# Routed rows evicted by ScalarE, and a new order of work on the way into the second attention

### What is the reference?

```
x = x + tanh(g_xattn[0]) * attention0(layernorm(x), ctx)
x = x + tanh(g_ffn[0])   * (swiglu_shared(h) + swiglu_expert[argmax](h * score)),  h = layernorm(x)
x = x + tanh(g_xattn[1]) * attention1(layernorm(x), ctx, bias, key mask)
x = x + tanh(g_ffn[1])   * sum_k v[k] * (relu(h (wi + A_k B_k)) wo),               h = layernorm(x)
```

### What does the change do?

The eviction of the routed rows moves from DVE to ACT, behind the tanh two tiles further on, and PE's down matmuls get one skew (j-3) to the end. PE's adapter product moves ahead of the second half of the V projection. Of the 27 fillers that stood between the V projection and the transposes of the first piece, 17 stay. On DVE `normalise` of pieces 0 and 1 moves between the `bn_stats` and the `bn_aggr` of the next piece, and `mean_rstd` of pieces 2 and 3 move ahead. The third and fourth piece's normalisation, transposes, eviction, Q projection and `q_evac` each come one pair sooner.

```diff
 # ACT, attention(1), pair n
                         exp(layer, n - 1, 1)
+                    if n == 1 and layer == 1:
+                        xnT_evac_half(2, 1)
...
                         q_evac(1)
+                        normalise(2, 3)
...
-                    if n == 2 and layer == 1:
-                        xnT_evac_half(2, 1)
-                    if n == 1:
-                        normalise(2 * layer, 2)
+                    if n == 1 and layer == 0:
+                        normalise(0, 2)
...
-                    if n == 1:
-                        normalise(2 * layer, 3)
+                    if n == 1 and layer == 0:
+                        normalise(0, 3)
 # ACT, routed rows
-            for j in range(SLOT_TILES + 1):
+            for j in range(SLOT_TILES + 3):
...
+                if j >= 3:
+                    w = j - 3
+                    act.wait_ge(s_y, w + 1)
+                    act.activation(ys[:, w, :], bank[6 + w % 2][:, 0:D], ACT.Copy).then_inc(s_ys, 1)
 # ACT, entry
-            for a in (0, 1):
-                normalise(2, a)
-                if a == 1:
-                    act.wait_ge(s_rh, SLOT_TILES)
-                    for n in range(POURED):
-                        score_evac(1, n)
-                xnT_evac(2, a)
-                if a == 0:
-                    q_evac(0)
+            normalise(2, 0)
+            xnT_evac(2, 0)
+            normalise(2, 1)
+            q_evac(0)
+            normalise(2, 2)
+            act.wait_ge(s_rh, SLOT_TILES)
+            for n in range(POURED):
+                score_evac(1, n)
+            xnT_evac(2, 1)
 # DVE, stats
-            def stats(q, a):
+            def stats(q, a, between=None):
...
                 link(ins)
+                if between:
+                    between()
 # DVE, attention, pair n
-                    if n == 3:
+                    if n == 3 - layer:
                         q_evac(layer, 2, 2)
...
+                    if n == 0 and layer == 1:
+                        mean_rstd(2, 3)
                     if n == 1:
                         for a in (2, 3):
                             if layer == 0:
                                 normalise(0, a)
-                            else:
-                                mean_rstd(2, a)
 # DVE, routed rows
-            def routed_rows(w):
-                dve.wait_ge(s_y, w + 1)
-                dve.tensor_copy(ys[:, w, :], bank[6 + w % 2][:, 0:D]).then_inc(s_ys, 1)
...
-                if j >= 2 and j != SLOT_TILES - 1:
-                    routed_rows(j - 2)
 # DVE, entry
-            for a in (0, 1):
-                residual2(a)
-            normalise(2, 0)
-            residual2(2)
-            normalise(2, 1)
+            residual2(0)
+            residual2(1, lambda: normalise(2, 0))
+            residual2(2, lambda: normalise(2, 1))
             residual2(3)
+            mean_rstd(2, 2)
             attention(1, relu_first)
 # PE, attention(1), pair n
-                    if n == 2 and layer == 1:
-                        xn_transpose(2, 2)
-                        xn_transpose(2, 3)
...
-                    if n == 0 and layer == 1:
-                        keep_warm(AV_BANK[0], 3)
...
+                    if n == 1 and layer == 1:
+                        q_proj(1, 2, 2)
                     if n >= 0:
                         transposes(layer, n, 0)
-                    if n == 2 and layer == 1:
-                        q_proj(1, 2, 2)
+                    if n == 0 and layer == 1:
+                        xn_transpose(2, 2)
+                        xn_transpose(2, 3)
 # PE, routed rows
-                if 3 <= j < SLOT_TILES:
+                if j >= 3:
                     routed_down(j - 3)
-                if j >= SLOT_TILES - 1:
-                    routed_down(j - 2)
 # PE, entry
-            for c in range(CH):
-                v_proj(1, c)
-                keep_warm(5, 4)
-
+            v_proj(1, 0)
             pe.wait_ge(d_lora, 16)
             mm(bank[4][:, :], lor[:, 0:D], lor[:, D:D + F1]).then_inc(s_wl, 1)
+            keep_warm(5, 4)
+            v_proj(1, 1)
+            keep_warm(5, 4)
             pe.wait_ge(s_ys, SLOT_TILES)
-            keep_warm(6, 8)
+            keep_warm(6, 3)
...
-            keep_warm(6, 4)
-            pe.wait_ge(s_res, RES_X2 + 1)
-            keep_warm(6, 5)
+            keep_warm(6, 3)
             pe.wait_ge(s_pow, stat_count(2, 0))
-            keep_warm(6, 2)
+            keep_warm(6, 3)
             xn_transpose(2, 0)
```

More of the change, by code:

```diff
@@ L684, in _ @@
                     act.activation(xsT[:, j % 2, :], bank[j % 2][:, 0:P], ACT.Copy).then_inc(s_xsT, 1)
-                if j >= 1:
+                if 1 <= j <= SLOT_TILES:
                     w = j - 1
@@ L1018, in _ @@
                 shared_out(c)
-            def routed_rows(w):
-                dve.wait_ge(s_y, w + 1)
-                dve.tensor_copy(ys[:, w, :], bank[6 + w % 2][:, 0:D]).then_inc(s_ys, 1)
-            for j in range(SLOT_TILES + 2):
-                if j == SLOT_TILES - 1:
-                    routed_rows(j - 2)
[L1026 to L1034, removed]
+            for j in range(SLOT_TILES):
+                g = bank[2 + j % 2]
+                dve.wait_ge(s_rt, j + 1)
+                link(dve.scalar_tensor_tensor(out=gac[:, j % 2, 0:F], in0=tnh[:, j % 2, 0:F], scalar=1.0,
+                                              in1=g[:, 0:F], op0=ALU.add, op1=ALU.mult))
+                if j >= 3:
+                    dve.wait_ge(s_y, j - 2)
+                dve.scalar_tensor_tensor(out=hrT[:, j % 3, :], in0=gac[:, j % 2, 0:F], scalar=0.5,
+                                         in1=g[:, F:2 * F], op0=ALU.mult, op1=ALU.mult).then_inc(s_rh, 1)
                 if j == 1:
@@ L1045, in _, with residual2 @@
             dve.tensor_tensor(weff, bank[4][:, :], wf1[:, 0:F1], ALU.add).then_inc(s_we, 1)
-            def residual2(a):
+            def residual2(a, between=None):
                 dve.wait_ge(d_yg[a], 16 if a else 32)
@@ L1052, in residual2 @@
                 dve.wait_ge(s_res, RES_X2 + a + 1)
-                stats(2, a)
-            for a in (0, 1):
-                residual2(a)
-            normalise(2, 0)
-            residual2(2)
-            normalise(2, 1)
+                stats(2, a, between)
+            residual2(0)
+            residual2(1, lambda: normalise(2, 0))
+            residual2(2, lambda: normalise(2, 1))
             residual2(3)
+            mean_rstd(2, 2)
             attention(1, relu_first)
```

### Where does the old version spend its time?

The page is one execution under the profiler, slowest core; times in us unless marked ns, Lnnn a source line. Parts: engine busy times, 40 slices in busy tenths (PEclk is TensorE's granted clock), DMA queues, the critical chain, the costliest instruction groups (busy, mean ns, idle before and its releaser), DMA issues.

```text
span 162.1 us, 4288 instructions
## 1 busy us (share of the span) xinstructions
PE 146.2 (90%) x1569; PEld 99.5 (61%) x1569; DVE 113.3 (70%) x325; ACT 89.5 (55%) x194; POOL 80.4 (50%) x98
## 2 busy tenths in 40 slices
PE   7679899998998997899997999799899889989993
PEld 2146457776854465899996645236577667434792
DVE  0489988899378895496775159489499995638471
ACT  3178978887455350344441331569577597668420
POOL 7296974681546779017766605177576631110000
DMA  4999999985411113545410040000000000000013
GB/s 133 297 418 407 295 275 274 272 178 128 84 16 27 52 50 83 129 83 100 92 37 15 4 129 0 0 2 4 0 4 2 4 0 4 0 0 0 0 39 91
DMA packets 21077, 15.11 MB, mean 93 GB/s; under 512 B 4773, under 2 KB 19623, under 8 KB 20802
## 3 DMA queue, kind: packets, MB, share of 16 engines
q1 hardware_dynamic: 19746, 13.26, 31.9%
q0 software_dynamic: 736, 1.07, 2.2%
q10 hardware_dynamic: 576, 0.53, 1.0%
HBM read 7.87 MB, written 6.91 MB: 91 GB/s over the span
## 4 chain that ended last, share of the span: by engine, by line
PE 54%; DVE 18%; ACT 13%; issue 9%; DMA 3%; POOL 1%; POOLq 0%; SPq 0%; DVEq 0%; ACTq 0%
PE bank L1084 24%; PE pair L1084 22%; PE bank L1177 4%; DMA xr<-x_in 3%; ACT big L590 3%; ACT Pe L585 2%; DVE Sa L797 2%; DVE Sa L774 2%; ACT xn L488 2%; DVE big L978 1%; POOL rstd L339 1%; DVE st L732 1%; PE bank L1134 1%; DVE Sx L956 1%; ACT Vx L522 1%
## 5 line engine op out<-in xcount | busy, mean ns | idle before, releaser
L365 POOL TENSOR_TENSOR Sx<-Sa,mx 128x512 f32<-128x512 f32 x21 | 22.0, 1048 | 15.8 <-ACT Pe L585 7.1
L339 POOL TENSOR_TENSOR rstd<-ve,nhalf 128x2 f32<-128x2 f32 x16 | 11.6, 724 | 26.9 <-DVE ve L738 26.7
L585 ACT ACTIVATE Pe<-Sx 128x512 f32<-128x512 f32 x32 | 19.7, 631 | 2.7 <-POOL Sx L365 1.8
L447 POOL DMA_INDIRECT routed_rows<-big x15 | 14.7, 980 | 12.7 <-DVE big L1021 8.1
L590 ACT ACTIVATE big<-bank 128x512 f32<-128x512 f32 x32 | 18.1, 595 | 4.7 <-PE bank L1177 4.6
L1177 PE MATMUL bank<-cst,Pe 128*128 128x128 f32 x128 | 18.5, 280 | 1.4 <-ACT Pe L585 1.2
L1177 PEld LDWEIGHTS bank<-cst,Pe 128*128 128x128 f32 x128 | 13.9, 140 | 6.9 <-ACT Pe L585 3.7
L1084 PEld LDWEIGHTS bank<-Vx,big 128*64 128x64 f32 x448 | 14.2, 138 | 5.3 <-ACT big L590 5.3
L1084 PE MATMUL bank<-Vx,big 128*64 128x18 f32 x448 | 15.6, 212 | 1.8 <-ACT big L590 1.7
L488 ACT ACTIVATE xn<-xr,nmr,rstd 128x128 f32<-128x128 f32 x22 | 9.9, 486 | 7.3 <-DVE nmr L744 7.1
L1084 PE MATMUL pair<-Kx,QT 32*64 32x256 f32 x256 | 12.6, 399 | 0.8 <-DVE Sa L797 0.6
(11 more groups left out here) (178 smaller groups left out, 314.6 us busy)
## 6 DMA issues: line engine op xcount, KB each, us to landing
sorted_rows<-empty SPq DMA_DIRECT2D x1, 4752.0 KB, 27.5
wgu<-rgu SPq DMA_DIRECT2D x1, 2048.0 KB, 14.1
wdn<-rdn SPq DMA_DIRECT2D x1, 1024.0 KB, 16.2
big<-sorted_rows SPq DMA_DIRECT2D x15, 66.0 KB, 2.0
ctxT<-ctx_in SPq DMA_DIRECT2D x2, 256.0 KB, 4.5
xr<-x_in SPq DMA_DIRECT2D x2, 256.0 KB, 5.9
wf<-ffn SPq DMA_DIRECT2D x1, 512.0 KB, 5.8
Kx<-KT SPq DMA_DIRECT2D x16, 32.0 KB
```

The source lines that it names most:

```text
L339: pool.tensor_tensor(rstd[:, w], ve[:, w], nhalf[:, w], ALU.pow).then_inc(s_pow, 1)
L365: pool.tensor_tensor(Sx[:, hh, :].rearrange("p (h k) -> p h k", h=HH), Sa[:, (2, n % 2)[hh], :].rearrange("p (h k) -> p h k", h=HH), last_ ...
L447: pool.indirect_dma_start(out=y_dram, out_offset=bass.IndirectOffsetOnAxis(ap=XS.bitcast(U32)[:, j, D:D + 1], axis=0), in_=ys[:, j, :], in ...
L585: act.activation(Pe[:, u % 3, :], Sx[:, hh, :], ACT.Exp).then_inc(s_exp, 1)
```

### What were the times without the change?

| | |
|---|---|
| median of 3 runs | 164.35 us |
| the profiled execution, its own time | 164.05 us |
| its span in the profile | 162.1 us |
| busy: PE, DVE, ACT, POOL | 146.2, 113.3, 89.5, 80.4 us |

### What was expected?

PE's list was taken to bound the entry, DVE what follows. At pair 4 the terms -2.1, -0.2, -2.35 and +0.5 gave -4.15, 0.2 given back: about -4.0, 160.35 us as a median, range 159.2 to 162.3.

### Faster or slower?

Change in run time: -1.5%.

The changed kernel takes 162.16 us (median of four executions, 161.52 to 162.26), the kernel before 164.39 us (four, 164.25 to 164.76): a ratio of 0.985 [0.982, 0.988]. It is faster by 2.2 us, where 4.0 were forecast. The execution profiled after the change took 162.26 us with a span of 160.4.

What follows compares the result with a forecast made beforehand.

Steps and rivals of the forecast that it cites:

- The bound of the entry: Entry of the second attention: PE's own list is the bound, the LayerNorm beside it has slack; DVE hardly waits from 118.63.
- The routed rows: Routed loop: 0.2 us from the removed DVE copy, 0.52 from the last gate product; PE's list behind starts 0.72 sooner.
- rival (e): ACT becomes the bound of the routed loop (162 to 164, 3%), or no entry gain reaches pair 4 (164.35, 2%).
- the first residual starts at 94.66 for 95.64: DVE's entry: sooner scatters bring the read-back at 92.35 for 93.33 and the first residual with it; bounds -0.5 and -1.0.
- only changes places: PE's entry: moving the adapter product was given no gain or cost of its own.
- rival (b): The read-back doesn't come sooner: first residual stays at 95.64, 1.0 us of the gain is lost (161.3, 9%).
- The fillers: PE's entry: ten fewer give -2.25 us, first transposes at 98.1 for 101.09; fillers end last by about 0.2, chains meet.
- ACT's order: ACT's entry: the third piece's two rows ahead of the score eviction cost 0.87 us, leaving -2.1 instead of -2.97.
- The third piece: Its Q eviction: DVE waits 0.5 us there for 2.35 before; bounds 0 and 1.7.
- rival (a): The third piece doesn't pay: DVE waits as long as before, 162.05 us (161.1 to 162.6, 16%).
- rival (d): PE's clock falls behind an idle stretch in the entry, 0.85 us lost per us at 1.2 GHz: above 164.7, 5%.
- The row from 8 to 10 us: Window cited on the clock rival: granted clock 1.00 although PE was busy for only 0.88 of 2.00 us.

Runs made afterwards that it cites:

- x12_both: The changed kernel with the edits of x6_act_order and x10_packet_early together: 159.37 us, 0.968 of the kernel before.
- x10_packet_early: The changed kernel with five of PE's first fillers cut into 45 narrow ones, 40 instructions more at its start: 160.79 us, 0.979 of the kernel before.
- x6_act_order: The changed kernel with ACT evicting the second piece's transpose and the scores before making the third piece's rows: 160.59 us, 0.973 of the kernel before.
- x5_third_undone: The changed kernel with the third and fourth piece's steps back in their old places: 163.13 us, 0.994 of the kernel before.

### Why was the prediction half right?

**The bound of the entry, right.** PE's list of fillers was the bound, and behind it DVE. The four residuals take the length worked out (96.90 to 103.47, 6.6 us for 6.4), unit_e of pair 0 follows without a wait, and from pair 4 on the steps are as before, so that its gain reaches the end.

**The routed rows, smaller than worked out.** ACT pays nothing for the copies: 0.28 us each, as its nearest row said, and the tile keeps its 1.45 us, so rival (e) falls. The Trainium skill ("ScalarE: Activation LUTs", Rules for kernel authors) states its factor of up to about three for bf16, which the prediction left out; these copies are fp32, and the two engines take 0.28 us alike. But the tile behind the removed copy did not get shorter (72.70 - 70.93 = 1.77 for 1.69): the last step of `mix` there took about 0.50 us instead of 0.22, in every run without the copy, for a reason that stays open. So of the 0.72 us that PE's list was to gain 0.5 came, the part of the last gate product: from this tile's gate products to the V projection it takes 18.50 us for 19.00 (70.93 to 89.43, before 70.64 to 89.64). The issue of the read-back came 0.33 to 0.75 us sooner (x12_both apart), not 0.98.

**The step that failed: "the first residual starts at 94.66 for 95.64".** I let the landing move rigidly with the issue, at 2.3 us. It took 3.9, since a fetch of PE's instructions now starts on one DMA engine before the read-back's data. The first residual is 2.24 us later than forecast: 1.6 of it is the landing, 0.65 the later issue. The unit_e of pair 0 is 2.34 late for it, which is nearly all of what is missing at pair 4 (116.99 - 114.5 = 2.49). The adapter product "only changes places" was the wrong sentence: it moved that fetch. My rival (b) had the residual stay at 95.64, for another reason; it even went back. That the range of 159.2 to 162.3 holds the measured time is luck: no rival had the late landing.

**The fillers, half right.** They are off the path, but the xn chain and not PE's list ends last: PE waits 1.44 us for rstd, the two chains don't meet. With the packet early (x10_packet_early) the transposes start at 98.31 without that wait, for 98.1 forecast.

**ACT's order, right, and not worth its price.** The 0.87 us were costed; x6_act_order, which also puts the second piece's eviction ahead of the scores, measures 1.0 and gets it back.

**The third piece, right.** The wait is 0.21 for 0.5 forecast. In the changed kernel the move is worth 1.0 us of the time (x5_third_undone); with ACT's order mended, pair 4 of x6_act_order starts 2.3 us ahead of that of x5_third_undone (115.33, 117.62). The time of 162.16 is that of rival (a), 162.05, but not its cause.

**The clock, rival (d) in part.** It fell behind the gap that the prediction named, 1.58 us without a matmul. The row from 8 to 10 us was no comparison: the 1.12 us without a matmul there lie in two waits of 0.77 and 0.47 us. The price was wrong: 0.5 us for some 3 us at 1.2 GHz, not 0.85 for each (10.34 us in 11 becoming 20.7 would be 0.88), for PE has idle time there that takes up the rest. It is more elsewhere. In x10_packet_early the clock stays full through the entry and falls later, in a stretch where PE is busy throughout:

```profile
129.00:131.00 2.00, 2.00 (x11) 1.99 (x11) 1.34 (x8) 1.90 (x4) 0.48 (x1) 0.52 0.00 0
131.00:133.00 2.00, 2.00 (x42) 1.68 (x42) 0.01 (x1) 0.60 (x1) 0.21 (x1) 0.63 0.04 8
```

Its last unit_e starts 0.8 us ahead of that of x6_act_order (125.23, 126.05), and its span ends 0.4 behind (159.2, 158.8): 1.2 us. x12_both, with the same start of the program and full clock, takes from its last unit_e to the end 32.7 us like x6_act_order, and x10_packet_early 34.0. What makes the clock fall in one kernel and not in the other isn't settled.

### What carries over to other kernels?

A transfer on a critical path is done when its last share is done, here one sixteenth: where its landing behind the issue changes though its size doesn't, look in the DMA view for a packet of the instruction queue around the issue, and try to move it with instructions placed where the engine is idle (here 40 moved it, 14 did not). Whoever moves work in a long instruction list can move these fetches too. And when an engine's order is changed to bring work forward, put what others wait for ahead of what is only early: that was worth a whole microsecond here.

### What did the runs show that I had not expected?

One instruction packet (0.9 to 1.7 us) decides when a read-back lands (2.2 or up to 4.1 us after its issue), and 40 narrow matmuls at the program's start took 1.9 us off the first residual. Two kernels whose PE timelines agree within 0.01 us keep or lose TensorE's full clock behind the same gap of 1.58 us. And at the same place of the loop a DVE instruction on 128x2 elements took 0.49 to 0.51 us in every run without the copy behind it, and 0.22 with it.
